# A recurrent block on one core: the bias moves from a matmul into the tanh, x is streamed, and the order of fillers, start and tail changes

## The chip, the cores and the metric

The kernel runs on 1 core of one Trainium2 chip. The metric is the device time of the launch in microseconds, the median of 3 runs. Lower is better.

## What is computed

The input x has 8 sequences of 512 steps with 128 features. A recurrence runs over the 512 steps, and two layer norms and a gated feed-forward network follow it:

```python
u = x @ Wi.T + bi;  sp = x @ Ws.T + bs
def step(state, inp):                       # 512 times, one after the other
    u_t, sp_t = inp
    state = tanh(state @ A.T + u_t @ B.T) + sp_t
    return state, state @ C.T
x = layernorm(x + ys @ Wo.T + bo)
h = silu(x @ wg.T) * (x @ wu.T)             # HIDDEN = 384, weights int / 127
x = layernorm(x + h @ wd.T)
```

## The kernel before

The kernel keeps h = tanh(...) instead of the state, so that the state is h + sp. With that, the argument of the tanh of step t is A h(t-1) + BWi x(t) + AWs x(t-1) + z, where BWi and AWs are products of weights made on TensorE (PE) at the start, and z is a constant vector made of both biases.

The sequence is cut into 32 blocks of 16 steps. One step has 8 columns (the batch), so a block has 128 columns. The functions named `period(k, parity)` on each engine do the work around block k:

- PE's `chain_step` multiplies A with the last h (8 columns) onto what already lies in the PSUM bank `pre_even` or `pre_odd`. It waits for ScalarE's last tanh. `chain_tanh` on ScalarE (ACT, L205) waits for that matmul, reads the bank and writes h. The two alternate 512 times.
- Every product on PE is split by `by_columns` into four matmuls of 32 weight columns (L238); an fp32 product shows as 8 records of weight load and matmul.
- Between two chain steps PE has other work, a *filler*: one product of 128 columns per step. `mix_h`, `mix_x` and `mix_bias` make the attention output of a block, `pre_x`, `pre_prev_x` and `pre_bias` fill the next block's bank, `transpose_x1`, `gate`, `up`, `residual` and `down` are the feed-forward part. `keep_warm` (448 bf16 columns of a tile `warm` into a bank that nobody reads) stands ahead of the filler.
- `pre_bias` puts z, held as a 128x128 tile `z_wide`, into the bank by a product with the identity.
- VectorE (DVE) does the norms (`norm1`, `norm2`), the copy of the transposed x1 (L465) and the gating (`hidden`, L472 and L476); GpSimd (POOL) takes the inverse roots (L163) and copies x into `x_blk` (L170). SP stores each block.

The order is written out by hand: step i of a block has the filler that `period` gives to i. PE's blocks 0 to 3 and 30 to 31 are straight code, blocks 4 to 29 are a loop over pairs of blocks. x comes in two transfers, 2 blocks on ACT's queue and the other 30 on SP's.

ACT's chain and PE's side of it are these lines:

```python
nc.scalar.activation(h[:, parity, i * BATCH:(i + 1) * BATCH],
                     pre[parity][:, i * BATCH:(i + 1) * BATCH], TANH).then_inc(h_ready, 1)
...
pe.wait_ge(h_ready, k * STEPS + i)
by_columns(pre[parity][:, at:at + BATCH], A_T, rhs, start=False, stop=True).then_inc(z_ready, 1)
```

Of the kernel before, what the change touches and what calls it, by code (L numbers as in the profile page):

```python
# [26 lines left out]
STEPS = 16  # L27
# [6 lines left out]
X_CHUNKS = [(0, 2 * BLK), (2 * BLK, SEQ * BATCH)]  # L34
TAIL_WARM = 8
# [4 lines left out]
def post_ln_recurrent_block(nc, x_t, w_chain, w_out, bo_row, w_gate_up, w_down, out):  # L40
# [5 lines left out]
    with ctx:  # L46
# [48 lines left out]
        warm_ps = bank("warm_ps")  # L95

# [6 lines left out]
        wc_loaded, wo_loaded, ffn_loaded = sem("wc_loaded"), sem("wo_loaded"), sem("ffn_loaded")  # L103
        x_loaded = [sem(f"x_loaded{i}") for i in range(len(X_CHUNKS))]
        warm_ready = sem("warm_ready")
# [16 lines left out]
        y_ready = sem("y_ready")  # L122
# [9 lines left out]
        @block.sync  # L132
        def _(sp):
            sp.dma_start(wc[:], w_chain[:, :]).then_inc(wc_loaded, 16)
            sp.dma_start(wo[:], w_out[:, :]).then_inc(wo_loaded, 16)
            sp.dma_start(bo_rows[:], bo_row[:, :].broadcast_to([BLK, D])).then_inc(wo_loaded, 16)
            a, b = X_CHUNKS[1]
            sp.dma_start(x_sb[:, a:b], x_t[:, a:b]).then_inc(x_loaded[1], 16)

            def store(k, parity):  # L140
                sp.wait_ge(y_ready, k + 1)
                sp.dma_start(out[bass.ds(k * BLK, BLK), :], y[:, parity, :]).then_inc(y_stored[parity], 16)

            with nc.sync.Fori(0, NBLK // 2) as j:
                store(j * 2, 0)
                store(j * 2 + 1, 1)
            for parity in range(2):
                sp.wait_ge(y_stored[parity], 16 * (NBLK // 2))

        @block.gpsimd  # L150
        def _(pool):
# [35 lines left out]
            with nc.gpsimd.Fori(1, NBLK // 2 - 1) as j:  # L187
                period(j * 2, 0)
                period(j * 2 + 1, 1)
# [7 lines left out]
        def _(act):  # L197
            a, b = X_CHUNKS[0]
            act.dma_start(x_sb[:, a:b], x_t[:, a:b]).then_inc(x_loaded[0], 16)
# [14 lines left out]
            def period(k, parity, ffn=True):  # L214
                for i in range(STEPS):
# [4 lines left out]
            period(0, 0, ffn=False)  # L220
# [5 lines left out]
            period(LAST, 1)  # L226
            for j in range(HT):
                gate_tanh(LAST, j, gate_ps=last_gate[j], tile=j)


        @block.tensor
        def _(pe):
# [21 lines left out]
            def pre_prev_x(k, parity):  # L254
                by_columns(pre[parity][:, 0:BLK], AWs_T, x_blk[:, parity, 0:BLK],
                           start=False, stop=False)

            def pre_bias(parity):
                by_columns(pre[parity][:, 0:BLK], ident[:], z_wide[:], start=False, stop=True)
# [84 lines left out]


            pe.wait_ge(wc_loaded, 16)
            by_columns(gate_ps[:, 0:D], Wi, B_T, start=True, stop=True).then_inc(products, 1)
            by_columns(up_ps[:, 0:D], Ws, A_T, start=True, stop=True).then_inc(products, 1)
            pe.wait_ge(wide_ready, 2)
            by_columns(pre[0][:, 0:BLK], B_T, bi_wide[:], start=True, stop=False)  # L350
            by_columns(pre[0][:, BATCH:BLK], A_T, bs_wide[:, 0:BLK - BATCH], start=False, stop=False)
            pe.wait_ge(folded, 1)
            pe.wait_ge(x_loaded[0], 16)
            by_columns(pre[0][:, 0:BLK], BWi_T, x_sb[:, 0:BLK], start=False, stop=False)
            pe.wait_ge(folded, 2)
            by_columns(pre[0][:, BATCH:BLK], AWs_T, x_sb[:, 0:BLK - BATCH], start=False, stop=True).then_inc(z_ready, 1)

            for i in range(1, STEPS):
                chain_step(0, i, 0)
                keep_warm(WARM // 2 if i in (11, 15) else WARM)  # L360
                if i in (6, 7, 10, 12, 13, 14):
                    keep_warm(192)
# [4 lines left out]
                if i == 3:  # L367
                    pe.wait_ge(consts_ready, 2)
                    by_columns(mix_ps[:, 0:BLK], A_T, bs_wide[:], start=True, stop=False)
                if i == 4:  # L370
                    by_columns(mix_ps[:, 0:BLK], B_T, bi_wide[:], start=False, stop=True).then_inc(products, 1)
                if i == 5:
                    pe.wait_ge(wo_loaded, 32)
                    by_columns(gate_ps[:, 0:D], C, Wo_T, start=True, stop=True).then_inc(products, 1)
                if i == 8:
                    pe.wait_ge(folded, 3)
                    pre_bias(1)
                if i == 9:
                    pe.wait_ge(folded, 4)
                    by_columns(up_ps[:, 0:D], Ws, WoC_T[:], start=True, stop=True).then_inc(products, 1)  # L380
                if i == 11:
                    by_columns(down_ps[:, 0:D], bs_wide[:], WoC_T[:], start=True, stop=True).then_inc(products, 1)
            pe.wait_ge(folded, 6)
            mix_bias()
            mix_x(0, 0)

            pe.wait_ge(x_loaded[1], 16)
            pe.wait_ge(weights_ready, 2)
            period(1, 1, ffn_down=0)
            period(2, 0, ffn_down=1)  # L390
            period(3, 1)
# [8 lines left out]
            keep_warm(512)  # L400
            residual(LAST - 1)
# [18 lines left out]
        def _(dve):  # L420
# [71 lines left out]
            def norm2(k, parity, stored=None):  # L492

                dve.wait_ge(down_ready, k + 1)
# [4 lines left out]
                ln_out(y[:, parity, :], v, 1, root2(k), y_ready)  # L499

            nc.vector.memset(warm[:], 0.0).then_inc(warm_ready, 1)  # L501

            dve.wait_ge(consts_ready, 2)
            dve.wait_ge(wc_loaded, 16)
            nc.vector.tensor_scalar(bi_wide[:], ones[:], bi_col, None, ALU.mult).then_inc(wide_ready, 1)
            nc.vector.tensor_scalar(bs_wide[:], ones[:], bs_col, None, ALU.mult).then_inc(wide_ready, 1)
            dve.wait_ge(products, 1)
            nc.vector.tensor_copy(BWi_T, gate_ps[:, 0:D]).then_inc(folded, 1)
            dve.wait_ge(products, 2)
            nc.vector.tensor_copy(AWs_T, up_ps[:, 0:D]).then_inc(folded, 1)  # L510
            dve.wait_ge(products, 3)
            nc.vector.tensor_copy(z_wide[:], mix_ps[:, 0:BLK]).then_inc(folded, 1)
            dve.wait_ge(products, 4)
            nc.vector.tensor_copy(WoC_T[:], gate_ps[:, 0:D]).then_inc(folded, 1)
            dve.wait_ge(products, 5)
            nc.vector.tensor_tensor(mix_x_T[:], ident[:], up_ps[:, 0:D], ALU.add).then_inc(folded, 1)
            dve.wait_ge(products, 6)
# [40 lines left out]
            dve.wait_ge(down_ready, LAST)  # L558
# [6 lines left out]
            ln_out(y[:, 0, :], w, 1, root2(LAST - 1), y_ready)  # L565
# [36 lines left out]
```

## Time and profile before

| | us |
|---|---|
| median of 3 runs | 304.58 (303.89 to 305.21) |
| the profiled execution | 304.31 |
| its span, first to last instruction | 302.3 |
| PE busy | 292.4 (97%) |
| ACT busy | 108.3 (36%) |
| DVE busy | 109.3 (36%) |
| POOL busy | 43.9 (15%) |
| granted TensorE clock, share of full | 0.994 |

PE's busy time holds the `keep_warm` products, 186.4 us of it, so its share says little about useful work. The span leaves out 2.0 us of the launch. All times below count from the span's start.

### The profile page before, as it was taken

To read this page: it belongs to the slowest core of one execution; us is meant where nothing else is said; L and a number is where in the kernel's file an instruction comes from. 1 tells how busy PE (TensorE), PEld (TensorE's weight loads), DVE (VectorE), ACT (ScalarE), POOL (GpSimd) and SP (SyncE) were. 2 spreads that over 40 slices of the span, in tenths; PEclk is the share of its full clock that TensorE was granted. 3 is DMA by queue.
4 is the path that set the end of the run, shared out by engine and by line. 5 is a ranking of instruction groups with operands and counts; after the bars stand their busy time and mean duration, and the time that the engine had idled before them with its cause. 6 is when DMAs were issued, how large, how long until landed. Compare 5 with 4: busy or idle time off the path is not lost.

```text
span 302.3 us, 23840 instructions
## 1 busy us (share of the span) xinstructions
PE 292.4 (97%) x10536; PEld 189.9 (63%) x10536; DVE 109.3 (36%) x367; ACT 108.3 (36%) x609; POOL 43.9 (15%) x103
## 2 busy tenths in 40 slices
PE   7799998999999999999999999999999999999994
PEld 4456665666666666666666666666666666666563
DVE  1123323333324333433343343324333433343343
ACT  1233332333333333333333333333333333333320
POOL 1011111011111101111110111111101111110120
PEclk9889999999999999999999999999999999999999
DMA  6500000000000000000000000000000000000000
GB/s 195 226 2 7 14 12 6 13 11 9 9 9 0 9 9 9 9 9 9 9 0 9 9 9 9 9 9 0 9 9 9 9 9 9 9 0 13 13 13 17
DMA packets 5639, 5.61 MB, mean 19 GB/s; under 512 B 624, under 2 KB 5232, under 8 KB 5488
## 3 DMA queue, kind: packets, MB, share of 16 engines
q1 hardware_dynamic: 5184, 4.53, 4.7%
q10 hardware_dynamic: 432, 0.72, 0.7%
q8 instruction: 21, 0.34, 0.5%
q14 instruction: 2, 0.02, 0.0%
HBM read 3.15 MB, written 2.10 MB: 17 GB/s over the span
## 4 chain that ended last, share of the span: by engine, by line
PE 94%; issue 3%; DMA 1%; DVE 1%; ACT 0%; POOLq 0%; POOL 0%; DVEq 0%
PE warm_ps L238 33%; PE pre_even L238 14%; PE pre_odd L238 14%; PE down_ps L238 9%; PE gate_ps L238 7%; PE mix_ps L238 7%; PE up_ps L238 7%; PE x1T_ps L238 2%; DMA wc<-w_chain 1%; ACT h L205 0%; POOLq L46 0%; DVE gt L472 0%; DVE hid L476 0%; POOL rs L163 0%; DVE y L445 0%
## 5 line engine op out<-in xcount | busy, mean ns | idle before, releaser
L238 PE MATMUL warm_ps<-warm 128*32 128x448 bf16 (+3 forms) x2032 | 186.4, 353 | 1.4 <-DVE warm L501 1.2
L205 ACT ACTIVATE h<-pre_even 128x8 f32<-128x8 f32 x256 | 45.3, 177 | 94.3 <-PE pre_even L238 94.3
L205 ACT ACTIVATE h<-pre_odd 128x8 f32<-128x8 f32 x256 | 45.3, 177 | 87.1 <-PE pre_odd L238 87.1
L163 POOL TENSOR_TENSOR rs<-rs,minus_half 128x1 f32<-128x1 f32 x64 | 35.1, 548 | 234.6 <-DVE rs L441 234.6
L238 PE MATMUL pre_even<-h,wc 128*32 128x8 f32 x2040 | 64.4, 187 | 1.3 <-issue 1.0
L238 PEld LDWEIGHTS pre_even<-h,wc 128*32 128x32 f32 x2040 | 41.3, 108 | 38.0 <-ACT h L205 5.8
L238 PE MATMUL pre_odd<-h,wc 128*32 128x8 f32 x2048 | 64.2, 186 | 0.3
L238 PEld LDWEIGHTS pre_odd<-h,wc 128*32 128x32 f32 x2048 | 40.9, 108 | 36.4 <-ACT h L205 2.8
L238 PEld LDWEIGHTS warm_ps<-warm 128*32 128x32 bf16 x2032 | 60.9, 100 | 3.5 <-issue 1.4
L472 DVE SCALAR_TENSOR_TENSOR gt<-th,gate_ps 128x384 f32<-128x384 f32 x31 | 17.2, 554 | 61.9 <-ACT th L211 61.9
L238 PE MATMUL down_ps<-wd,hid 128*32 128x128 f32 x768 | 38.1, 271 | 0.5 <-DVE hid L476 0.5
L238 PE MATMUL gate_ps<-x_T,wgu 128*32 128x128 f32 x752 | 38.0, 271 | 0.0
L238 PE MATMUL up_ps<-x_T,wgu 128*32 128x128 f32 x752 | 37.7, 271 | 0.0
L465 DVE COPY x_T<-x1T_ps 128x128 f32<-128x128 f32 x32 | 9.3, 292 | 60.7 <-PE x1T_ps L238 60.7
L238 PEld LDWEIGHTS gate_ps<-x_T,wgu 128*32 128x32 f32 x752 | 24.2, 108 | 5.6
L238 PEld LDWEIGHTS down_ps<-wd,hid 128*32 128x32 f32 x768 | 24.4, 108 | 5.4 <-DVE hid L476 0.8
L238 PEld LDWEIGHTS up_ps<-x_T,wgu 128*32 128x32 f32 x752 | 24.2, 108 | 5.6
L211 ACT ACTIVATE th<-gate_ps 128x128 f32<-128x128 f32 x94 | 25.6, 272 | 0.0
L445 DVE TENSOR_SCALAR x<-mix_ps,mv,rs 128x128 f32<-128x128 f32 x32 | 13.1, 409 | 20.6 <-POOL rs L163 20.6
L445 DVE TENSOR_SCALAR y<-down_ps,mv,rs 128x128 f32<-128x128 f32 x32 | 13.1, 409 | 20.6 <-POOL rs L163 20.6
L476 DVE TENSOR_TENSOR hid<-gt,up_ps 128x384 f32<-128x384 f32 x31 | 17.2, 554 | 1.1
L437 DVE BATCH_NORM_AGGREGATE mv<-stats 128x2 f32<-128x6 f32 x64 | 11.7, 182 | 6.0
(78 smaller groups left out, 222.5 us busy)
## 6 DMA issues: line engine op xcount, KB each, us to landing
out<-y SPq DMA_DIRECT2D x32, 64.0 KB, 1.5
x_sb<-x_t SPq DMA_DIRECT2D x1, 1920.0 KB, 11.1
wgu_int<-w_gate_up ACTq DMA_DIRECT2D x1, 384.0 KB, 4.6
wc<-w_chain SPq DMA_DIRECT2D x1, 257.0 KB, 3.7
wd_int<-w_down ACTq DMA_DIRECT2D x1, 192.0 KB, 6.4
x_sb<-x_t ACTq DMA_DIRECT2D x1, 128.0 KB, 3.9
wo<-w_out SPq DMA_DIRECT2D x1, 128.0 KB, 3.9
bo_rows<-bo_row SPq DMA_DIRECT2D x1, 64.0 KB, 6.2
```

Source lines behind the costliest of these rows:

```text
L163: nc.gpsimd.tensor_tensor(rs[:, n, 1:2], rs[:, n, 0:1], minus_half[:], ALU.pow).then_inc(root_ready, 1)
L205: nc.scalar.activation(h[:, parity, i * BATCH:(i + 1) * BATCH], pre[parity][:, i * BATCH:(i + 1) * BATCH], TANH).then_inc(h_ready, 1)
L211: nc.scalar.activation(th[:, j, :], gate_ps[:, j * BLK:(j + 1) * BLK], TANH, scale=0.5).then_inc(th_ready, 1)
L238: last = mm(out[c:c + WIDE], weights[:, c:c + WIDE], moving, start=start, stop=stop, skip_group_check=True)
L437: return signal(nc.vector.bn_aggr(mv[:, n, :], stats[:, n, :]))
L445: nc.vector.tensor_scalar(dst, v, mv[:, n, 0:1], rs[:, n, 1:2], ALU.subtract, ALU.mult).then_inc(done, 1)
L465: nc.vector.tensor_copy(x1_T[:], x1T_ps[:, 0:BLK]).then_inc(x1T_copied, 1)
L472: gated = signal(nc.vector.scalar_tensor_tensor(out=gt[:], in0=th[:], scalar=1.0, in1=tiles(gate_ps), op0=ALU.add, op1=ALU.mult))
L476: nc.vector.tensor_tensor(hid[:], gt[:], tiles(up_ps), ALU.mult).then_inc(hid_ready, 1)
```

## The change

- **Bias.** `z_wide`, `bi_wide` and `pre_bias` go. A tile `bias` [128, 2] holds the bias of the first step and that of all others. Every `chain_tanh` now passes a [128, 1] column of it as `bias`; before, the bias was the constant 0.
- **x and the weights at the start.** `w_chain` comes in three transfers, x as 2 blocks, 4 blocks and then 13 pairs issued on SP between the stores. The first step has a small product of its own, 8 columns into `first_ps`. ACT waits for the first bias column ahead of its first tanh.
- **Fillers.** Each of the 16 steps of a block has `keep_warm` and one filler. The extra short `keep_warm` products go. `warm` becomes a constant of the program, one value read again for all 512 columns.
- **Loop.** PE's blocks 1 to 30 are one loop over 15 pairs. In the first pass `residual` and `down` work on cleared tiles, so the counts of `down_ready`, `down_free` and `hid_ready` shift by one or two.
- **Tail.** The last block has its own order, with gate and up one step earlier and ACT's gate tanhs two steps earlier; `residual(LAST - 1)` moves ahead of the end; 4 instead of 8 `keep_warm` products stand ahead of the last transpose; the last store is cut in two halves, on SP and ACT.

```diff
-TAIL_WARM = 8
+AHEAD = 6
+TAIL_WARM = 4
...
-        z_wide = sb("z_wide", [D, BLK])
-        bs_wide, bi_wide = sb("bs_wide", [D, BLK]), sb("bi_wide", [D, BLK])
+        bias = sb("bias", [D, 2])
+        first_bias, step_bias = bias[:, 0:1], bias[:, 1:2]
...
-        warm = sb("warm", [128, 512], mybir.dt.bfloat16)
+        warm = nc.const_aps.tensor(1.0, [128, 512], mybir.dt.bfloat16)
...
-            sp.dma_start(wc[:], w_chain[:, :]).then_inc(wc_loaded, 16)
+            sp.dma_start(wc[:, D:3 * D], w_chain[:, D:3 * D]).then_inc(bw_loaded, 16)
+            sp.dma_start(wc[:, 3 * D:4 * D + 2], w_chain[:, 3 * D:4 * D + 2]).then_inc(ws_loaded, 16)
...
-            sp.dma_start(x_sb[:, a:b], x_t[:, a:b]).then_inc(x_loaded[1], 16)
+            sp.dma_start(x_sb[:, 2 * BLK:AHEAD * BLK], x_t[:, 2 * BLK:AHEAD * BLK]).then_inc(x_streamed, 16)
...
+            def load_pair(j):
+
+                sp.wait_ge(x_streamed, (j + 1) * 16)
+                at = bass.ds((j * 2 + AHEAD) * BLK, 2 * BLK)
+                sp.dma_start(x_sb[:, at], x_t[:, at]).then_inc(x_streamed, 16)
...
-                                     TANH).then_inc(h_ready, 1)
+                                     TANH, bias=step_bias).then_inc(h_ready, 1)
...
-                    if ffn and 13 <= i < 13 + HT:
-                        gate_tanh(k - 1, i - 13)
+                    if gates_at and gates_at <= i < gates_at + HT:
+                        gate_tanh(k - 1, i - gates_at)
...
+            act.wait_ge(folded, 2)
+            act.wait_ge(z_ready, 1)
+            nc.scalar.activation(h[:, 0, 0:BATCH], first_ps[:, 0:BATCH], TANH,
+                                 bias=first_bias).then_inc(h_ready, 1)
+            act.wait_ge(folded, 4)
...
-            period(LAST, 1)
+            period(LAST, 1, gates_at=11)
...
-            def residual(k, first=False):
-                if not first:
-                    pe.wait_ge(y_ready, k)
+            def residual(k):
+                pe.wait_ge(down_free, k + 2)
                 by_columns(down_ps[:, 0:D], x1_T[:], ident[:], start=True, stop=False)
             def down(k, j, tile=0):
-                pe.wait_ge(hid_ready, k + 1 + tile)
+                pe.wait_ge(hid_ready, k + 2 + tile)
                 last = by_columns(down_ps[:, 0:D], hid[:, j, :], wd[:, j * D:(j + 1) * D],
                                   start=False, stop=(j == HT - 1))
                 if j == HT - 1:
                     last.then_inc(down_ready, 1)
-            def period(k, parity, ffn_down=2, nxt=True):
+            def period(k, parity):
                 for i in range(STEPS):
                     chain_step(k, i, parity)
-                    if i != 8:
-                        keep_warm(WARM)
-                    if not ffn_down and 4 <= i < 8:
-                        keep_warm(192)
+                    keep_warm(WARM)
                     if i == 0:
                         mix_h(1 - parity)
-                    if i == 1 and nxt:
+                    if i == 1:
+                        residual(k - 2)
+                    if 2 <= i < 2 + HT:
+                        down(k - 2, i - 2)
+                    if i == 5:
                         pre_x(k + 1, 1 - parity)
-                    if i == 2 and nxt:
+                    if i == 6:
                         pre_prev_x(k + 1, 1 - parity)
-                    if i == 3 and nxt:
-                        pre_bias(1 - parity)
-                    if i == 4 and ffn_down:
-                        residual(k - 2, first=(ffn_down == 1))
-                    if 5 <= i < 5 + HT and ffn_down:
-                        down(k - 2, i - 5)
+                    if i == 7:
+                        transpose_x1(k - 1, 1 - parity)
                     if i == 8:
-                        transpose_x1(k - 1, 1 - parity)
                         mix_bias()
-                    if i == 9:
+                    if 9 <= i < 9 + HT:
+                        gate(k - 1, i - 9)
+                    if 12 <= i < 12 + HT:
+                        up(i - 12)
+                    if i == STEPS - 1:
                         mix_x(k, parity)
-                    if 10 <= i < 10 + HT:
-                        gate(k - 1, i - 10)
-                    if 13 <= i < 13 + HT:
-                        up(i - 13)
-            pe.wait_ge(warm_ready, 1)
...
-            with nc.tensor.Fori(2, NBLK // 2 - 1) as j:
-                period(j * 2, 0)
+            with nc.tensor.Fori(0, NBLK // 2 - 1) as j:
                 period(j * 2 + 1, 1)
-            period(LAST - 1, 0)
-            period(LAST, 1, nxt=False)
+                period(j * 2 + 2, 0)
+            last_period()
```

## Rows read from the trace of the kernel before

**Rows 1.** The page: the chain that ended last, share of the span by engine

```profile
PE 94%; issue 3%; DMA 1%; DVE 1%; ACT 0%; POOLq 0%; POOL 0%; DVEq 0%
```

**Rows 2.** Timeline, steps of block 31: start us, duration us, engine line operation, [idle before <-releaser]

```profile
282.44 0.37 PE L238 MATMUL warm_ps<-warm 128*32 128x448 bf16 x4
...
282.62 0.40 PE L238 MATMUL mix_ps<-WoC_T,h 128*32 128x128 f32 x8
...
282.89 0.25 PE L238 MATMUL pre_odd<-h,wc 128*32 128x8 f32 x8
...
283.21 0.18 ACT L205 ACTIVATE h<-pre_odd 128x8 f32<-128x8 f32 x1 [0.37 <-PE pre_odd L238]
283.44 0.16 PEld L238 LDWEIGHTS pre_odd<-h,wc 128*32 128x32 f32 x8 [0.37 <-ACT h L205]
...
283.75 0.18 ACT L205 ACTIVATE h<-pre_odd 128x8 f32<-128x8 f32 x1 [0.37 <-PE pre_odd L238]
```

**Rows 3.** Windows of one block each (0, 4, 5, 6): length, PE, PEld, DVE, ACT, POOL busy, clock, DMA share, GB/s

```profile
7.07:18.60 11.53, 9.52 (x300) 5.96 (x304) 1.90 (x6) 2.83 (x16) 0.00 (x0) 0.85 0.41 172
...
45.10:55.25 10.15, 9.19 (x332) 5.96 (x328) 3.31 (x12) 3.34 (x19) 1.34 (x3) 1.00 0.04 11
55.25:64.55 9.30, 9.18 (x332) 6.05 (x328) 3.36 (x12) 3.34 (x20) 1.34 (x3) 1.00 0.05 12
64.55:73.26 8.71, 8.71 (x332) 5.76 (x328) 3.30 (x12) 3.34 (x20) 1.34 (x3) 1.00 0.03 8
```

**Rows 4.** Groups by form, ACT and DVE: xcount, busy us, mean ns, idle before

```profile
L205 ACT ACTIVATE h<-pre_odd 128x8 f32<-128x8 f32 x256 | 45.3, 177 | 87.1 <-PE pre_odd L238 87.1
L205 ACT ACT_TABLE_LOAD x1 | 1.3, 1283 | 2.2 <-issue 2.2
L445 DVE TENSOR_SCALAR x<-mix_ps,mv,rs 128x128 f32<-128x128 f32 x32 | 13.1, 409 | 20.6 <-POOL rs L163 20.6
L465 DVE COPY x_T<-x1T_ps 128x128 f32<-128x128 f32 x32 | 9.3, 292 | 60.7 <-PE x1T_ps L238 60.7
L521 DVE TENSOR_SCALAR wgu<-wgu_int 128x768 f32<-128x768 int32 x1 | 0.6, 555 | 0.0
L523 DVE TENSOR_SCALAR wd<-wd_int 128x384 f32<-128x384 int32 x1 | 0.4, 355 | 0.0
L506 DVE TENSOR_SCALAR bs_wide<-ones,wc 128x128 f32<-128x128 f32 x1 | 0.3, 313 | 0.0
L505 DVE TENSOR_SCALAR bi_wide<-ones,wc 128x128 f32<-128x128 f32 x1 | 0.3, 287 | 3.4 <-DMA wc<-w_chain 3.4
```

**Rows 5.** Timeline of the start, up to the first tanh

```profile
1.25 2.67 PE L238 MATMUL warm_ps<-warm 128*32 128x496 bf16 x24 [1.25 <-DVE warm L501]
...
4.51 0.66 PE L238 MATMUL gate_ps<-wc 128*32 128x128 f32 x8 [0.59 <-DMA wc<-w_chain]
...
7.07 0.18 ACT L205 ACTIVATE h<-pre_even 128x8 f32<-128x8 f32 x1 [3.58 <-PE pre_even L238]
```

**Rows 6.** The chain in order of time, in block 0: start us, us, what

```profile
11.78 1.75 issue
```

**Rows 7.** The page, DMA issues: KB each, median us to landing (issued at 2.18 and 1.72)

```profile
x_sb<-x_t SPq DMA_DIRECT2D x1, 1920.0 KB, 11.1
...
bo_rows<-bo_row SPq DMA_DIRECT2D x1, 64.0 KB, 6.2
```

**Rows 8.** Timeline of the tail, after the last h, which starts at 290.83

```profile
291.80 0.55 DVE L476 TENSOR_TENSOR hid<-gt,up_ps 128x384 f32<-128x384 f32 x1
292.27 0.29 DVE L431 BATCH_NORM_STATS2 stats<-mix_ps 128x6 f32<-128x128 f32 x1
...
293.09 1.91 PE L238 MATMUL warm_ps<-warm 128*32 128x512 bf16 x32
...
293.77 0.38 DVE L445 TENSOR_SCALAR x<-mix_ps,mv,rs 128x128 f32<-128x128 f32 x1
...
294.60 0.35 PEld L238 LDWEIGHTS x1T_ps<-ident,x 128*32 128x32 f32 x8
```

More of the change, by code:

```diff
@@ L71, in post_ln_recurrent_block @@
         mix_x_T = sb("mix_x_T", [D, D])
-        z_wide = sb("z_wide", [D, BLK])
-        bs_wide, bi_wide = sb("bs_wide", [D, BLK]), sb("bi_wide", [D, BLK])
+        bias = sb("bias", [D, 2])
+        first_bias, step_bias = bias[:, 0:1], bias[:, 1:2]
+        bs_wide = sb("bs_wide", [D, BLK])
         out_rows = sb("out_rows", [BLK, D])
-        warm = sb("warm", [128, 512], mybir.dt.bfloat16)
+        warm = nc.const_aps.tensor(1.0, [128, 512], mybir.dt.bfloat16)
         ones = sb("ones", [128, BLK])
@@ L95, in post_ln_recurrent_block @@
         warm_ps = bank("warm_ps")
+        first_ps = x1T_ps
         last_gate = [pre[0], pre[1], gate_ps]
         last_up = [up_ps, x1T_ps, mix_ps]
-        wc_loaded, wo_loaded, ffn_loaded = sem("wc_loaded"), sem("wo_loaded"), sem("ffn_loaded")
-        x_loaded = [sem(f"x_loaded{i}") for i in range(len(X_CHUNKS))]
-        warm_ready = sem("warm_ready")
+        bw_loaded, ws_loaded, a_loaded = sem("bw_loaded"), sem("ws_loaded"), sem("a_loaded")
+        wo_loaded, ffn_loaded = sem("wo_loaded"), sem("ffn_loaded")
+        x_loaded, x_streamed = sem("x_loaded"), sem("x_streamed")
         consts_ready = sem("consts_ready")
@@ L212, in gate_tanh, with period @@
                                      scale=0.5).then_inc(th_ready, 1)
-            def period(k, parity, ffn=True):
-                for i in range(STEPS):
+            def period(k, parity, gates_at=12, first=0):
+                for i in range(first, STEPS):
                     chain_tanh(k, i, parity)
-                    if ffn and 13 <= i < 13 + HT:
-                        gate_tanh(k - 1, i - 13)
-            period(0, 0, ffn=False)
+                    if gates_at and gates_at <= i < gates_at + HT:
[5 more added lines that the diff above has]
+            act.wait_ge(folded, 4)
+            period(0, 0, gates_at=None, first=1)
             period(1, 1)
@@ L225, in _ @@
             period(LAST - 1, 0)
-            period(LAST, 1)
+            period(LAST, 1, gates_at=11)
             for j in range(HT):
                 gate_tanh(LAST, j, gate_ps=last_gate[j], tile=j)
+            act.wait_ge(down_free, LAST + 3)
+            act.dma_start(out[LAST * BLK + BLK // 2:SEQ * BATCH, :], y[BLK // 2:BLK, 1, :]).then_inc(y_stored[1], 16)
         @block.tensor
@@ L255, in pre_prev_x @@
                 by_columns(pre[parity][:, 0:BLK], AWs_T, x_blk[:, parity, 0:BLK],
-                           start=False, stop=False)
-            def pre_bias(parity):
-                by_columns(pre[parity][:, 0:BLK], ident[:], z_wide[:], start=False, stop=True)
+                           start=False, stop=True)
             def keep_warm(columns):
@@ new lines, in period, with last_period @@
+                    if i == STEPS - 1:
+                        mix_x(k, parity)
+            def last_period():
+                for i in range(STEPS):
+                    chain_step(LAST, i, 1)
+                    keep_warm(WARM)
+                    if i == 0:
+                        mix_h(0)
+                    if i == 1:
+                        residual(LAST - 2)
+                    if 2 <= i < 2 + HT:
+                        down(LAST - 2, i - 2)
+                    if i == 6:
+                        transpose_x1(LAST - 1, 0)
+                    if i == 7:
+                        mix_bias()
+                    if 8 <= i < 8 + HT:
+                        gate(LAST - 1, i - 8)
+                    if 11 <= i < 11 + HT:
+                        up(i - 11)
+                    if i == 14:
+                        mix_x(LAST, 1)
+                    if i == 15:
+                        residual(LAST - 1)
@@ L341, in _ @@
             for _ in range(6):
                 keep_warm(496)
-            pe.wait_ge(wc_loaded, 16)
+            pe.wait_ge(bw_loaded, 16)
             by_columns(gate_ps[:, 0:D], Wi, B_T, start=True, stop=True).then_inc(products, 1)
+            pe.wait_ge(ws_loaded, 16)
+            by_columns(down_ps[:, 0:1], B_T, bi_col, start=True, stop=True).then_inc(products, 1)
+            pe.wait_ge(a_loaded, 16)
             by_columns(up_ps[:, 0:D], Ws, A_T, start=True, stop=True).then_inc(products, 1)
-            pe.wait_ge(wide_ready, 2)
@@ L350, in _ @@
-            by_columns(pre[0][:, 0:BLK], B_T, bi_wide[:], start=True, stop=False)
-            by_columns(pre[0][:, BATCH:BLK], A_T, bs_wide[:, 0:BLK - BATCH], start=False, stop=False)
             pe.wait_ge(folded, 1)
[L353 to L356, printed above, removed]
+            pe.wait_ge(x_loaded, 16)
@@ new lines, in _ @@
+            by_columns(first_ps[:, 0:BATCH], BWi_T, x_sb[:, 0:BATCH], start=True, stop=True).then_inc(z_ready, 1)
+            by_columns(mix_ps[:, 0:1], B_T, bi_col, start=True, stop=False)
+            by_columns(mix_ps[:, 0:1], A_T, bs_col, start=False, stop=True).then_inc(products, 1)
+            by_columns(pre[0][:, BATCH:BLK], BWi_T, x_sb[:, BATCH:BLK], start=True, stop=False)
+            pe.wait_ge(folded, 3)
+            by_columns(pre[0][:, BATCH:BLK], AWs_T, x_sb[:, 0:BLK - BATCH], start=False, stop=True)
@@ L358, in _ @@
             for i in range(1, STEPS):
                 chain_step(0, i, 0)
-                keep_warm(WARM // 2 if i in (11, 15) else WARM)
-                if i in (6, 7, 10, 12, 13, 14):
-                    keep_warm(192)
+                keep_warm(WARM)
                 if i == 1:
@@ L366, in _ @@
                     pre_prev_x(1, 1)
-                if i == 3:
-                    pe.wait_ge(consts_ready, 2)
-                    by_columns(mix_ps[:, 0:BLK], A_T, bs_wide[:], start=True, stop=False)
                 if i == 4:
-                    by_columns(mix_ps[:, 0:BLK], B_T, bi_wide[:], start=False, stop=True).then_inc(products, 1)
-                if i == 5:
                     pe.wait_ge(wo_loaded, 32)
                     by_columns(gate_ps[:, 0:D], C, Wo_T, start=True, stop=True).then_inc(products, 1)
[L375 to L379, printed above, removed]
+                if i == 6:
+                    pe.wait_ge(folded, 5)
                     by_columns(up_ps[:, 0:D], Ws, WoC_T[:], start=True, stop=True).then_inc(products, 1)
-                if i == 11:
+                if i == 7:
+                    pe.wait_ge(wide_ready, 1)
                     by_columns(down_ps[:, 0:D], bs_wide[:], WoC_T[:], start=True, stop=True).then_inc(products, 1)
[L383 to L387, printed above, removed]
-            pe.wait_ge(weights_ready, 2)
-            period(1, 1, ffn_down=0)
-            period(2, 0, ffn_down=1)
-            period(3, 1)
-            with nc.tensor.Fori(2, NBLK // 2 - 1) as j:
-                period(j * 2, 0)
+                if i == 12:
+                    pe.wait_ge(folded, 7)
+                    mix_bias()
+                if i == 15:
+                    mix_x(0, 0)
+            pe.wait_ge(weights_ready, 2)
+            with nc.tensor.Fori(0, NBLK // 2 - 1) as j:
                 period(j * 2 + 1, 1)
-            period(LAST - 1, 0)
-            period(LAST, 1, nxt=False)
+                period(j * 2 + 2, 0)
+            last_period()
             pe.wait_ge(h_ready, SEQ)
             mix_h(1)
-            keep_warm(512)
-            residual(LAST - 1)
             for j in range(HT):
@@ L498, in norm2 @@
                     dve.wait_ge(y_stored[parity], stored * 16)
[L499 to L506, printed above, removed]
+                ln_out(y[:, parity, :], v, 1, root2(k), down_free)
             dve.wait_ge(products, 1)
@@ L509, in _ @@
             dve.wait_ge(products, 2)
+            nc.vector.tensor_copy(first_bias, down_ps[:, 0:1]).then_inc(folded, 1)
+            dve.wait_ge(products, 3)
             nc.vector.tensor_copy(AWs_T, up_ps[:, 0:D]).then_inc(folded, 1)
-            dve.wait_ge(products, 3)
-            nc.vector.tensor_copy(z_wide[:], mix_ps[:, 0:BLK]).then_inc(folded, 1)
             dve.wait_ge(products, 4)
+            nc.vector.tensor_copy(step_bias, mix_ps[:, 0:1]).then_inc(folded, 1)
+            dve.wait_ge(consts_ready, 2)
+            dve.wait_ge(ws_loaded, 16)
+            nc.vector.tensor_scalar(bs_wide[:], ones[:], bs_col, None, ALU.mult).then_inc(wide_ready, 1)
+            nc.vector.memset(x1_T[:], 0.0).then_inc(down_free, 2)
+            nc.vector.memset(hid[:], 0.0).then_inc(hid_ready, 1)
+            dve.wait_ge(products, 5)
             nc.vector.tensor_copy(WoC_T[:], gate_ps[:, 0:D]).then_inc(folded, 1)
-            dve.wait_ge(products, 5)
+            dve.wait_ge(products, 6)
             nc.vector.tensor_tensor(mix_x_T[:], ident[:], up_ps[:, 0:D], ALU.add).then_inc(folded, 1)
-            dve.wait_ge(products, 6)
+            dve.wait_ge(products, 7)
             dve.wait_ge(wo_loaded, 32)
```

39 lines of the change are left out of this document (23 added, 16 removed).

## The prediction, made before the changed kernel was run

> **What bounds the kernel now.** I first read the page's chain of work that ended last: PE has 94% of it [rows 1]. That alone misleads, because PE's queue holds `keep_warm` work that would give way. So I went to the timeline of single steps. In a step whose only filler is `keep_warm`, PE stands idle 0.37 us until ACT's tanh is done, ACT stands idle 0.37 us until PE's chain product is done, and the tanhs start 0.54 us apart [rows 2]. The loop PE, tanh, PE is the bound. In a loaded step the warm product takes PE 0.18 us (282.44 to 282.62) and the filler the 0.27 us until the next chain product starts at 282.89 [rows 2]. Loaded and unloaded steps are equally long, so the fillers are hidden. The windows by block give the pitch: an undisturbed block is 8.71 us, 0.5444 us a step [rows 3].
>
> The profiled span then reads as four terms. The first tanh starts at 7.07 [rows 5]. The last starts at 290.83 [rows 8], 511 pitches later: 511 x 0.5444 = 278.2. The difference of the two starts is 283.76, so 5.56 us of stalls lie between: 2.82 in block 0, 1.44 in block 4, 0.59 in block 5 [rows 3], 0.7 in smaller pieces elsewhere. The tail is 302.30 - 290.83 = 11.47. The launch adds 304.31 - 302.3 = 2.0, and the median of the runs is 0.27 above the profiled one.
>
> **The bias in the tanh.** This is the edit that counts, since whatever it adds to one tanh is paid 511 times. What it takes away is worth nothing here: `pre_bias` was one filler of 16 per block, under cover of the tanh. What it adds is a column operand, one value per partition that ACT must read, in each of the 512 chain tanhs. The trace has no such tanh: the 177 ns of [rows 4] are with a constant. The nearest rows are DVE's. The norm's output, 128 columns from PSUM with two column operands (mv and rs), takes 409 ns, a plain copy of the same size 292: 117 ns more. From SBUF, the two weight conversions with constants give 200 ns for 384 columns, so 128 columns would take 355 - 133 = 222 ns; `bs_wide` and `bi_wide`, the same size with one column operand, take 313 and 287: 91 and 65 ns more [rows 4].
>
> So the bounds are nothing (if the operand is read while ACT waits) and 117 ns, and the one-operand rows say 65 to 91. The cost is a latency, not a rate, and it depends little on the number of operands. I take the mean of the three, 91 ns. I take it in full, because the tanh starts only when PE's product is there and is 0.18 us long alone; nothing else of ACT runs into it that could hide a read. The pitch becomes 0.6354, and 511 x 0.6354 = 324.7, or 46.5 us more.
>
> The Trainium skill, ScalarE: Activation LUTs, section What ACT_TABLE_LOAD costs, states that an ACTIVATE with immediate scale and bias takes 186 ns plus 0.833 per column, and that each [128,1] pointer operand adds about 93 ns. For 8 columns that is 193, near this trace's 177 [rows 4]; the pointer's part no row here shows on ACT. An estimate with its 93 ns would put the median at 344.6.
>
> **The start.** PE's six warm products end at 3.92 and waited until 1.25 for a memset [rows 5]; with the constant tile they can start at about 0.8 and end at 3.5. The first transfer is half as large, so the first product starts near 3.5 instead of 4.51 [rows 5]. It takes 0.66 [rows 5], its copy 0.29 [rows 4], and the copy of the first bias column follows behind it on DVE: about 4.6. Now ACT's wait for that column stands ahead of its first tanh, and the table load stands directly at that tanh. Before, it ran at 2.2, hidden; now I expect 1.28 us of it [rows 4] behind the wait: 5.9, first tanh at 5.95. The bounds are 5.2 (the load runs early) and 7.1 (nothing gained).
>
> **The stalls.** In block 0 PE runs dry for 1.75 us from 11.78 with nothing to wait for [rows 6], and it comes back at 13.53. The large x transfer, issued at 2.18, lands at 13.3 [rows 7]. I read the stall as a fetch of program code behind it, with a slower clock afterwards (0.85 in that block [rows 3]). With 256 KB in place of 1920 it goes. Later, blocks 4 and 5 are the first pass of PE's loop; the second pass, block 6, is the same code without a stall [rows 3]. So new code arrives at one step per (10.15 + 9.30) / 32 = 0.608 us. At a pitch of 0.635 that is fast enough, and the first pass, now blocks 1 and 2, hides it. The new order could stall PE in block 0 for `wo_loaded`: the bo transfer landed at 1.72 + 6.2 = 7.9 [rows 7], and the product that needs it comes at about 8.2. I leave 0.3 for all stalls; the bounds are 0 and 2.5.
>
> **The block order.** Each new wait has cover. `hid` of a block ends at 292.35, 1.5 us after the block's last tanh starts [rows 8], which is 0.98 after the next block's first; one step earlier it is 0.43. `down` now stands at step 2, 1.04 after that tanh by the filler's place [rows 2], so 0.6 is left; were that gone, each block would lose the difference, with `chain_step` queued behind `down` on PE. The x1 of a block is needed at step 7 instead of 8, which the step gained on DVE pays for. `mix_x` at step 15 holds back POOL's copy of x by 6 steps; it has 5 steps until `pre_x`, for 0.3 us. The x pairs go through SP between two stores, 13 of them; SP waits there for the pair before, issued some 17 us earlier, against the 6.2 us that the slowest small transfer took [rows 7]. Nothing for all of these.
>
> **The tail.** Counted from the start T of the last tanh: before, statistics start at T + 1.44 since DVE was still at `hid` until 292.35, x1 is written from T + 2.94 to T + 3.32, and the transpose starts at T + 3.77, because PE is still in its eight warm products until 295.00 [rows 8]. After: `hid` is done earlier, h ends at T + 0.27, the product adds 0.47, statistics start at T + 0.81, x1 at T + 2.21 (1.4 later; 0.1 of the old 1.5 was DVE's other work), ends at T + 2.61, transpose at T + 2.66. The rest, 302.30 - 294.60 = 7.70, stays; halving the last store I count at nothing (0 to 0.3 less). Tail 10.36, 1.1 less.
>
> **Sum.** 5.95 + 324.7 + 0.3 + 10.36 = 341.3 of span, 343.3 with the launch, 343.6 as a median: 13% slower.
>
> **The rivals.**
> - *The column operand costs nothing*, read while ACT waits its 0.37 us [rows 2]. Then the other edits decide: 5.95 + 278.2 + 2.5 of stalls (the first pass of the loop stalls as before, 2.0, plus 0.5) + 10.27 = 296.9, median 299.2, faster by 1.8%. For it speaks the idle time; against it, that DVE's norm also waits (20.6 us over 32, 0.64 each [rows 4]) and still shows the longer duration. It decides below (304.58 - 299.2) / 511 = 0.011 us per tanh.
> - *It costs in part*, 25 to 60 ns: 312 to 330. Nothing in the rows lies there.
> - *The constant tile reads at half rate*, the same word for 448 columns. PE would need 0.18 more than its 0.45 for warm and filler besides 0.09 for the chain: 0.72 a step, and 5.95 + 368 + 10.4 + 2.3 = 387. No row speaks for it.
>
> **How the numbers follow.** The forecast 0.80, the free operand 0.13, the partial cost 0.04, the slow tile 0.03. The likeliest case's own range runs over 65 to 117 ns, 13.3 us to each side: 330 to 357, and I keep it as the range, since it leaves out 0.2. A change within 0.5% is about what cannot be told here; it needs a cost of 8 to 14 ns, 0.02, taken from the free and partial cases. Faster 0.13, slower 0.85.
>
> **What would show it.** The group of the chain tanhs near 270 ns instead of 177, with PE's wait for ACT longer by as much; blocks of 10.2 us; first tanh near 6, the table load just ahead of it; no stall near 12 us; the transpose of the last block 2.7 after the last tanh. A chain tanh of 177 ns, or one of 270 with a pitch of 0.545, would make the prediction wrong.

## The result, and the profile after

The changed kernel takes 343.92 us (median of 4 runs, 343.79 to 344.0) against 304.47 for the kernel before in the same set: ratio 1.1294, 95% interval 1.1269 to 1.1319. The forecast was 343.6, with a range of 330 to 357.

The groups on ACT, by form, are where it went; xcount, then busy us and mean ns, then idle before and its releaser:

```profile
L222 ACT ACTIVATE h<-pre_odd,bias 128x8 f32<-128x8 f32 x256 | 68.5, 268 | 86.3 <-PE pre_odd L262 86.3
L222 ACT ACTIVATE h<-pre_even,bias 128x8 f32<-128x8 f32 x255 | 68.3, 268 | 86.5 <-PE pre_even L262 86.5
L228 ACT ACTIVATE th<-gate_ps 128x128 f32<-128x128 f32 x94 | 25.3, 269 | 0.0
L239 ACT ACT_TABLE_LOAD x1 | 1.3, 1283 | 5.1 <-PE x1T_ps L262 5.1
```

A chain tanh takes 268 ns, before 177 [rows 4]: 91 ns more. Below, *pitch* is the time from the start of one chain tanh to the start of the next. The timeline of block 31 shows the same step as [rows 2]:

```profile
324.54 0.27 ACT L222 ACTIVATE h<-pre_odd,bias 128x8 f32<-128x8 f32 x1 [0.37 <-PE pre_odd L262]
324.86 0.16 PEld L262 LDWEIGHTS pre_odd<-h,wc 128*32 128x32 f32 x8 [0.23 <-ACT h L222]
...
324.94 0.37 PE L262 MATMUL warm_ps<-const-bfloat16-1.0 128*32 128x448 bf16 x4
325.18 0.27 ACT L222 ACTIVATE h<-pre_odd,bias 128x8 f32<-128x8 f32 x1 [0.37 <-PE pre_odd L262]
325.49 0.16 PEld L262 LDWEIGHTS pre_odd<-h,wc 128*32 128x32 f32 x8 [0.46 <-ACT h L222]
```

ACT still waits 0.37 us for PE's product, as before. PE's weight load waits 0.23 for the tanh after a loaded step, and 0.46 after one with `keep_warm` alone, 0.09 more than the 0.37 of before. The tanhs start 0.64 us apart. In the windows, blocks 0, 1, 2 and 6 (columns as in [rows 3]) then take:

```profile
6.43:16.66 10.23, 8.43 (x252) 4.06 (x256) 1.61 (x5) 4.28 (x16) 0.08 (x1) 1.00 0.10 35
16.66:26.84 10.18, 10.18 (x328) 5.50 (x324) 2.10 (x7) 4.79 (x19) 0.83 (x3) 1.00 0.02 5
26.84:37.02 10.18, 10.18 (x328) 5.54 (x324) 3.40 (x12) 4.78 (x20) 1.36 (x3) 1.00 0.08 23
67.55:77.73 10.18, 10.18 (x328) 5.54 (x324) 3.40 (x12) 4.79 (x19) 1.34 (x4) 1.00 0.07 19
```

Blocks 1 to 30 take 10.17 or 10.18 us, 0.636 a step. The first pass of the loop, blocks 1 and 2, no longer differs from the others, and block 0 has 0.05 of stall where it had 2.82 [rows 3]. So the new order and the x pairs between the stores cost nothing that shows. The start and the tail in the timeline answer to [rows 5] and [rows 8]:

```profile
0.83 2.67 PE L262 MATMUL warm_ps<-const-bfloat16-1.0 128*32 128x496 bf16 x24 [0.83 <-PEq L623]
...
3.65 0.66 PE L262 MATMUL gate_ps<-wc 128*32 128x128 f32 x8 [0.15 <-DMA wc<-w_chain]
...
5.13 1.28 ACT L239 ACT_TABLE_LOAD   x1 [5.13 <-PE x1T_ps L262]
...
6.43 0.27 ACT L239 ACTIVATE h<-x1T_ps,bias 128x8 f32<-128x8 f32 x1
```

```profile
331.54 0.27 ACT L222 ACTIVATE h<-pre_odd,bias 128x8 f32<-128x8 f32 x1 [0.37 <-PE pre_odd L262]
...
332.35 0.30 DVE L459 BATCH_NORM_STATS2 stats<-mix_ps 128x6 f32<-128x128 f32 x1 [0.47 <-PE mix_ps L262]
...
333.72 0.41 DVE L473 TENSOR_SCALAR x<-mix_ps,mv,rs 128x128 f32<-128x128 f32 x1 [0.20 <-POOL rs L178]
...
334.18 0.16 PEld L262 LDWEIGHTS x1T_ps<-ident,x 128*32 128x32 f32 x8 [0.87 <-DVE x L473]
```

The table load stands behind ACT's two waits, so also behind PE's first product, and delays the first tanh to 6.43. The last transpose starts 2.64 us after the last tanh, where it was 3.77.

### The profile page after: what moved, and what is told of

The parts are those of the page before. It is cut to its first block, busy times and chain, and to the rows that moved or that the text cites. A ratio compares the mean times of both kernels' runs of the same rounds, so it can differ in the third digit from the quotient of the medians.

```text
span 342.1 us, 23662 instructions
## 1 busy us (share of the span) xinstructions
PE 333.6 (97%) x10384; PEld 181.2 (53%) x10384; DVE 112.0 (33%) x368; ACT 154.6 (45%) x609; POOL 45.4 (13%) x103
## 4 chain that ended last, share of the span: by engine, by line
PE 95%; issue 1%; ACT 1%; DMA 1%; DVE 0%; POOL 0%; POOLq 0%; DVEq 0%; ACTq 0%
PE warm_ps L262 30%; PE pre_odd L262 18%; PE pre_even L262 18%; PE down_ps L262 8%; PE mix_ps L262 6%; PE gate_ps L262 6%; PE up_ps L262 6%; PE x1T_ps L262 2%; DMA wc<-w_chain 1%; ACT h L222 1%; ACT L239 0%; POOL rs L178 0%; POOLq L46 0%; DVE x L473 0%; DVE y L473 0%
## 5 line engine op out<-in xcount | busy, mean ns | idle before, releaser
L262 PE MATMUL warm_ps<-const-bfloat16-1.0 128*32 128x448 bf16 (+2 forms) x2096 | 193.4, 353 | 0.8 <-PEq L623 0.8
L222 ACT ACTIVATE h<-pre_odd,bias 128x8 f32<-128x8 f32 x256 | 68.5, 268 | 86.3 <-PE pre_odd L262 86.3
L222 ACT ACTIVATE h<-pre_even,bias 128x8 f32<-128x8 f32 x255 | 68.3, 268 | 86.5 <-PE pre_even L262 86.5
L262 PEld LDWEIGHTS pre_even<-h,wc 128*32 128x32 f32 x2040 | 40.1, 108 | 62.2 <-ACT h L222 60.9
L262 PE MATMUL pre_even<-h,wc 128*32 128x8 f32 x2040 | 63.4, 186 | 2.5 <-ACT h L222 1.5
L262 PEld LDWEIGHTS warm_ps<-const-bfloat16-1.0 128*32 128x32 bf16 x2096 | 62.5, 99 | 1.9 <-issue 1.7
L262 PE MATMUL down_ps<-wd,hid 128*32 128x128 f32 x792 | 38.8, 271 | 0.0
L185 POOL COPY x_blk<-x_sb 128x136 f32 (+1 forms) x31 | 9.2, 298 | 122.9 <-PE mix_ps L262 115.8
```

What stands on the lines that cost most here:

```text
L185: nc.gpsimd.tensor_copy(x_blk[:, parity, :], x_sb[:, bass.ds(k * BLK - BATCH, BATCH + BLK)]).then_inc(x_blk_ready, 1)
L262: last = mm(out[c:c + WIDE], weights[:, c:c + WIDE], moving, start=start, stop=stop, skip_group_check=True)
```

## The experiments

Each was compared with runs of the kernel before on the same chip, whose medians there were 304.6 to 304.9. Ratios are to these.

**The operand alone, in the kernel before.**

```diff
-                                     TANH).then_inc(h_ready, 1)
+                                     TANH, bias=zero[:]).then_inc(h_ready, 1)
```

`zero` is a [128, 1] tile that DVE clears first; ACT waits for it once.

> The kernel before, with one edit: every chain tanh takes a [128, 1] column of zeros as its bias in place of the constant 0; the result stays that of before. Theory 1 (the column operand adds its latency to the chain): chain tanh 268 ns instead of 177, pitch 0.636 instead of 0.5444, so 304.5 + 511 x 0.091 = 351, less 2 to 3 us because code now arrives fast enough in blocks 2 to 5: 348 to 349. Theory 2 (the longer pitch of the changed kernel comes from the new order of fillers or the constant tile): 304.5, unchanged.

Measured: 347.2 (346.36 to 347.46), ratio 1.1368 (1.1283 to 1.1453).

```profile
L207 ACT ACTIVATE h<-pre_odd,zero 128x8 f32<-128x8 f32 x256 | 68.4, 267 | 86.7 <-PE pre_odd L241 86.7
L207 ACT ACT_TABLE_LOAD x1 | 1.3, 1283 | 6.9 <-PE pre_even L241 6.9
```

The tanh and the pitch (0.636) are those of the changed kernel. So the operand accounts for the loss without any other edit. The time is 1 us below the 348 to 349 expected: from the first to the last tanh the trace has 333.87 - 8.24 = 325.63 us, so only 0.5 us of stalls over 511 pitches, where the kernel before had 5.56. The longer pitch costs 47 us and gives back 5 us of stalls, not 2 to 3. The table load moved behind ACT's waits here too (6.9 us idle before it, 2.2 in [rows 4]), and the first tanh with it, from 7.07 to 8.24. This kernel has two waits ahead of its first tanh; the kernel before has one, and its load ran at 2.2.

**The changed kernel without the operand.**

```diff
-                                     TANH, bias=step_bias).then_inc(h_ready, 1)
+                                     TANH).then_inc(h_ready, 1)
```

> The changed kernel with the constant bias in all chain tanhs but the first; it leaves the bias of the other 511 steps out, with no product in its place. Theory 1: pitch back at 0.5444, first pass of the loop stalls for code again by about 2 us; first tanh at 6.43 and tail 10.5 as in the changed kernel: 6.4 + 278.2 + 2.5 + 10.5 + 2.0 = 299.6. Theory 2: pitch stays at 0.636, 344. A third, PE as the bound at the shorter pitch because of one filler in each of the 16 steps: a pitch of 0.55 to 0.56, 303 to 308.

Measured: 298.83 (298.57 to 299.41), ratio 0.9798 (0.9725 to 0.9872). The windows of blocks 1, 2 and 3:

```profile
15.43:24.15 8.72, 8.72 (x328) 5.53 (x324) 2.01 (x7) 3.34 (x19) 0.86 (x2) 1.00 0.02 6
24.15:33.69 9.54, 9.03 (x328) 5.74 (x324) 3.44 (x12) 3.34 (x19) 1.40 (x3) 1.00 0.09 25
33.69:42.42 8.73, 8.73 (x328) 5.55 (x324) 3.34 (x12) 3.34 (x20) 1.39 (x3) 1.00 0.03 8
```

The pitch is back at 0.545 with one filler in each of 16 steps, so neither the new order nor the constant tile makes PE the bound. The operand costs 343.92 - 298.83 = 45.1 us. All other edits together are worth about 2% in this version, which leaves the bias of 511 steps out and so computes something else; the fifth experiment has them with the bias in place. The first pass stalls again at the short pitch, 0.8 us in block 2.

**The same operand off the chain.** The column of zeros goes to the gate tanhs of the kernel before:

```diff
-                                     scale=0.5).then_inc(th_ready, 1)
+                                     scale=0.5, bias=zero[:]).then_inc(th_ready, 1)
```

> The kernel before, with the column of zeros given to the 96 gate tanhs instead; the result stays that of before. If the operand costs only where the chain of PE and ACT runs through it: gate tanhs of 272 + 91 = 363 ns, and a time within 0.2 us of before, 304.5, plus at most 3 x 0.09 in the tail. If it costs ACT's sequencer a stall wherever it stands, the chain tanh behind each gate tanh is late, up to 96 x 0.09 = 8.6 us: 313.

Measured: 306.33 (304.34 to 307.99), ratio 1.0046 (1.001 to 1.0081).

```profile
L213 ACT ACTIVATE th<-gate_ps,zero 128x128 f32<-128x128 f32 x94 | 34.0, 361 | 0.0
L207 ACT ACTIVATE h<-pre_odd 128x8 f32<-128x8 f32 x256 | 45.4, 177 | 85.1 <-PE pre_odd L241 80.1
```

The gate tanhs grew from 272 to 361 ns, 94 times, and the chain tanhs kept their pitch of 0.545. The 8.6 us of the rival are not there. The time is 1.5 us above before, though, and the interval leaves out 1, where at most 0.5 was expected. The first tanh accounts for 0.97 of it (8.04), again behind a moved table load and two waits. The tail, where the last three gate tanhs are waited for, is 305.18 - 293.49 = 11.69 instead of 11.47. The rest is not attributed; stalls in the first blocks differ from run to run. The same latency on the same engine costs nothing in the blocks where nothing waits for it.

**Two operands.**

```diff
-                                     TANH, bias=step_bias).then_inc(h_ready, 1)
+                                     TANH, bias=step_bias, scale=ones[:, 0:1]).then_inc(h_ready, 1)
```

> The changed kernel with a second column operand in each chain tanh but the first, a scale of ones; the result stays the same. If each operand adds its own latency: chain tanh 359 ns, 343.9 + 511 x 0.091 = 390.4. If the operands are read together, as the 117 ns for two on DVE against 65 to 91 for one suggest: tanh 268 to 294, 344 to 357.

Measured: 390.86 (390.62 to 391.75), ratio 1.2817 (1.2721 to 1.2914).

```profile
L222 ACT ACTIVATE h<-pre_odd,bias,ones 128x8 f32<-128x8 f32 x256 | 91.7, 358 | 86.6 <-PE pre_odd L263 86.6
```

The second operand adds 90 ns to the 91 of the first, and 46.9 us to the kernel. On ACT each column operand is paid by itself.

**The bias back on PE, in the changed kernel.** `z_wide` is made from the bias column, `pre_bias` stands in step 8 in place of that step's `keep_warm`, chain tanhs but the first take the constant; blocks 0 and 1 get their bias products ahead of the loop:

```diff
                     chain_step(k, i, parity)
-                    keep_warm(WARM)
+                    if i != 8:
+                        keep_warm(WARM)
...
                     if i == 8:
+                        pre_bias(1 - parity)
                         mix_bias()
```

> The changed kernel with the bias of all steps but the first back on PE: a tile of the bias column, spread over 128 columns, goes into each bank by a product with the identity, in step 8 in place of that step's keep_warm; chain tanhs take the constant again. The result is the whole one. Theory 1 (the operand in the tanh is the whole loss, the other edits are a gain): pitch 0.5446, the extra product hidden, 298.8 as without any bias, 1.8 to 2.0% faster than before. If the place for the product costs PE something now that every step has a filler: 299.5 to 303.

Measured: 300.55 (300.21 to 301.33), ratio 0.9857 (0.9828 to 0.9885). Nothing of the computation is left out, and it is 1.4% faster than the kernel before. That is 1.7 us above the version without the bias and not the 298.8 of the first theory; it lies in the 299.5 to 303 of the second. The pitch is 0.545. Windows of blocks 0, 1, 2 and 6 show the rest:

```profile
6.38:15.67 9.29, 8.22 (x260) 4.40 (x264) 1.77 (x6) 2.92 (x16) 0.00 (x0) 1.00 0.13 43
15.67:25.41 9.74, 9.37 (x332) 6.11 (x328) 2.01 (x7) 3.34 (x19) 0.86 (x2) 1.00 0.02 5
25.41:35.07 9.66, 9.05 (x330) 5.96 (x326) 3.54 (x12) 3.34 (x19) 1.40 (x3) 1.00 0.08 25
61.53:70.30 8.77, 8.77 (x330) 5.58 (x324) 3.43 (x12) 3.34 (x19) 1.39 (x3) 1.00 0.07 19
```

Blocks 0 to 2 hold 2.5 us of stalls, and some later passes of the loop take 8.77 to 8.87 instead of 8.72. From first to last tanh it is 282.0 us, 3.7 over 511 pitches; without the bias it was 279.83, 1.5 over. That the 8 more instructions in each block shift the loop against the pieces in which code arrives is only a guess; no run here tells.

**The table load drawn forward.** On top of that, a tanh of one column that nobody reads stands ahead of the waits for the first chain tanh, behind one wait of its own.

```diff
+            act.wait_ge(consts_ready, 1)
+            nc.scalar.activation(th[:, 0, 0:1], ones[:, 0:1], TANH)
             act.wait_ge(folded, 2)
```

> The kernel with the bias on PE, and a tanh of one column, whose result nobody reads, ahead of ACT's first wait. It draws the table load forward to 2.7 us. If the load behind the wait is what sets the first tanh: first tanh at 5.1 to 5.3 instead of 6.4 to 6.6, second at about 6.4 instead of 7.2, where PE's products for block 0 then bind, so 0.7 less: 298.1. If PE's products bind already: no change, 298.8.

Measured: 299.37 (299.24 to 300.9), ratio 0.9824 (0.9794 to 0.9855), 1.2 less than the run beside it.

```profile
2.71 1.28 ACT L239 ACT_TABLE_LOAD   x1 [2.71 <-issue]
...
5.07 0.27 ACT L242 ACTIVATE h<-x1T_ps,bias 128x8 f32<-128x8 f32 x1 [0.87 <-DVE prev_x_T L546]
...
5.78 0.41 PE L265 MATMUL pre_even<-z_wide,ident 128*32 128x120 f32 x8 [0.26 <-DVE z_wide L551]
...
6.38 0.18 ACT L223 ACTIVATE h<-pre_even 128x8 f32<-128x8 f32 x1 [1.05 <-PE pre_even L265]
```

The first tanh is 1.3 us earlier, at 5.07, the second 0.7, at 6.38, since it now waits for the bias product of block 0. All that follows hangs on the second, so the start explains the 0.7 us that were expected. The other 0.5 us of the medians is not explained: 6 runs of this version spread over 1.7 us.

**One store instead of two halves**, on top of that: the last block goes out by `store(LAST, 1)` on SP.

> The kernel with the bias on PE and the early table, with the last block stored by one transfer on SP instead of two halves on SP and ACT. If the halves cost issue time (0.53 and 0.56 us each against 0.33 for a whole one): the stretch from the last tanh to the end is 0.2 us shorter, 0.2 less than the run beside it. If half the data lands sooner: 0.1 to 0.3 more.

Measured: 299.2 (298.48 to 299.79), ratio 0.981 (0.9781 to 0.9839). From the last tanh to the end, windows of the version with halves and of this one:

```profile
287.53:298.04 10.51, 5.67 (x160) 3.81 (x152) 5.00 (x20) 0.89 (x4) 1.64 (x3) 0.98 0.05 14
```

```profile
287.56:297.50 9.94, 5.66 (x160) 3.80 (x152) 4.99 (x20) 0.89 (x4) 1.65 (x3) 0.90 0.05 15
```

In the profiles the stretch is 0.57 us shorter; the medians differ by 0.2, within their spread. In both traces y is complete 7.92 us after the last tanh, so all of the 0.57 lies in the store. This version has the lowest median of those that compute everything, though it is not clear of the one before it.

**keep_warm as one product** over 128 weight columns instead of four over 32, on top of that:

```diff
-                by_columns(warm_ps[:, 0:columns], warm[:, 0:128], warm[:, 0:columns], start=True, stop=True)
+                mm(warm_ps[:, 0:columns], warm[:, 0:128], warm[:, 0:columns], start=True, stop=True,
+                   skip_group_check=True)
```

> The kernel with the bias on PE, the early table and one store, with keep_warm as one product over all 128 weight columns instead of four over 32 each: 2 instructions instead of 8 in each step. If code fetch is what stalls the first pass of PE's loop: 34 instead of 40 instructions a step, no stall there, 0.8 us less than the run beside it. If the load of 128 weight columns cannot lie under the product before it, as those of 32 do, PE becomes the bound: a pitch of 0.56 to 0.65, 306 to 350.

Measured: 367.7 (367.57 to 368.05), ratio 1.2059 (1.2026 to 1.2091). The timeline of one step of block 8 or 9:

```profile
100.15 0.36 PE L286 MATMUL warm_ps<-const-bfloat16-1.0 128*128 128x448 bf16 x1
100.31 0.18 ACT L222 ACTIVATE h<-pre_even 128x8 f32<-128x8 f32 x1 [0.52 <-PE pre_even L262]
100.44 0.16 PEld L262 LDWEIGHTS gate_ps<-x_T,wgu 128*32 128x32 f32 x8 [0.20 <-issue]
```

The version with the four-way split shows the same stretch of a step so:

```profile
100.50 0.37 PE L262 MATMUL warm_ps<-const-bfloat16-1.0 128*32 128x448 bf16 x4
100.50 0.32 PEld L262 LDWEIGHTS gate_ps<-x_T,wgu 128*32 128x32 f32 x8
100.69 0.40 PE L262 MATMUL gate_ps<-x_T,wgu 128*32 128x128 f32 x8
```

With the split, the filler's weight loads start together with the warm product, and the filler 0.19 us after it. With one product, loads and filler start only 0.29 us after it, and the warm product itself starts 0.16 us after the chain product (99.99 to 100.15) instead of 0.09. Blocks take 10.98 us, 0.686 a step, and PE is the bound. Both are above what was expected (0.56 to 0.65, at most 350 us). The two delays add 0.17 us a step and the pitch grew by 0.14, so the slack of PE at the short pitch was some 0.03 us (an estimate from these rows). Whether code arrives fast enough with fewer instructions, the other question of this run, can't be told at this pitch.

**x late, in the kernel before.** 4 blocks of x at the start, the other 26 after 12 steps.

```diff
+            sp.dma_start(x_sb[:, a:6 * BLK], x_t[:, a:6 * BLK]).then_inc(x_loaded[1], 16)
+            sp.wait_ge(h_ready, 12)
+            sp.dma_start(x_sb[:, 6 * BLK:b], x_t[:, 6 * BLK:b]).then_inc(x_rest, 16)
...
+            pool.wait_ge(x_rest, 16)
```

> The kernel before, with the large x transfer cut: 4 blocks at the start, the other 26 blocks (1664 KB) issued once ACT has done 12 steps, at about 13 us. The result stays the same. If code fetch queued behind the x transfer makes the stall at 11.8: that stall falls from 2.1 us over the pitch to under 0.4, and a fetch under the late transfer, between 14 and 24 us, is late instead, with a stall of 1 to 2 us there; time 303 to 305. If the stall has nothing to do with x: it stays at 2.1 us in step 8 of block 0.

Measured: 303.93 (303.46 to 307.32), ratio 0.9996 (0.9961 to 1.0032). Windows of blocks 0 and 1, then the chain in order of time:

```profile
6.38:15.20 8.82, 8.53 (x300) 4.76 (x304) 1.90 (x6) 2.84 (x17) 0.00 (x0) 1.00 0.24 54
15.20:26.38 11.18, 9.03 (x316) 5.45 (x312) 1.50 (x6) 3.33 (x19) 1.16 (x3) 1.00 0.30 125
```

```profile
18.59 2.13 issue
```

Block 0 has lost its stall, and a stall of 2.1 us stands at 18.59, under the transfer that was issued at 12.58 and took 8.2. The 2.1 us are a little above the 1 to 2 expected. The stall follows the x transfer. A late bulk transfer only moves it. That it is a fetch of code fits the instruction queue of the profile (q8, pieces of 16 KB): in the kernel before and the three other variants with the whole transfer at the start, its first piece starts at 11.2 to 11.8 us, in this run at 7.6 and in the changed kernel at 8.1. Here the next starts at 11.4 and then none until 18.4. In the kernel before, the pieces behind the transfer came every 3.4 to 4.1 us. So the pieces are late while the large transfer runs; what in the transfer holds them up, no run here shows.

The clock accounts for part of block 0 in the kernel before. After the stall, with PE nearly idle for 1.9 us, its granted clock was 0.50, and the tanhs there stand 0.59 to 0.91 us apart:

```profile
13.60:16.00 2.40, 2.40 (x64) 1.95 (x68) 0.29 (x1) 0.53 (x3) 0.00 (x0) 0.50 0.04 7
```

In the gate-column run the stall of block 0 was 1.5 us at a clock of 1.00, and the tanhs behind it are 0.54 apart at once; the stall of this run, 2.1 us, left the clock at 1.00 too.

With x in pairs and the same short pitch, in the version with the constant bias, block 0 took 15.43 - 6.55 = 8.88 us: no such stall.

**Four warm products in the tail, in the kernel before** (`TAIL_WARM = 4`).

> The kernel before, with 4 instead of 8 keep_warm products ahead of the last transpose. If the eight hold the transpose back: it starts 0.05 us after x1 is written, 3.35 us after the start of the last tanh instead of 3.77, and the tail is 0.4 us shorter, 11.05 instead of 11.47; if the clock falls in the idle time instead, the products behind it are longer and the tail gains nothing.

Measured: 302.98 (302.1 to 304.59), ratio 0.9952 (0.9924 to 0.9981).

```profile
291.85 0.18 ACT L205 ACTIVATE h<-pre_odd 128x8 f32<-128x8 f32 x1 [0.20 <-PE pre_odd L238]
...
295.21 0.16 PEld L238 LDWEIGHTS x1T_ps<-ident,x 128*32 128x32 f32 x8 [0.56 <-DVE x L445]
```

The transpose starts 3.36 us after the last tanh, and the tail is 302.73 - 291.85 = 10.88 instead of 11.47, 0.2 shorter than expected. The 0.2 comes from how the transpose was read: in [rows 8] its weight load starts at 294.60, but its matmul only at 294.81, behind the warm products; here both start at 295.21. The eight warm products thus cost the tail 0.6 us. The medians differ by 1.6; the rest is not the tail's and is not explained.

## Why the prediction was right, point by point

| term, us | forecast | measured |
|---|---|---|
| first tanh | 5.95 | 6.43 |
| 511 pitches and stalls | 324.7 + 0.3 | 325.11 |
| tail | 10.36 | 10.58 |
| span | 341.3 | 342.1 |

- **The bias in the tanh** was sized at 91 ns from DVE's rows and is 91 ns. The path was right; that the size came out to the nanosecond was luck. It was the mean of three values of another engine, 65, 91 and 117, and the 117 was for two operands. That it is paid in full in each step is shown from both sides: the operand alone in the kernel before (347.2), and its removal from the changed kernel (298.83). The argument that ACT's idle 0.37 us hides nothing holds: it is still 0.37, and the pitch grew by (10.18 - 8.71) / 16 = 0.092.
- **One sentence of that step fell**: that the cost depends little on the number of operands. It came from 117 ns for two on DVE; on ACT two cost 181. It did enter the sum: with 117 / 2 = 58.5 per operand the mean is 71.5 ns, and the forecast would have been 10 us lower, 333.6. The right sentence gives the worse number.
- The Trainium skill (ScalarE: Activation LUTs, What ACT_TABLE_LOAD costs) states about 93 ns for each pointer operand. By that rule the estimate was 344.6; the measured 90 and 91 ns agree.
- **The start** was 0.48 too early. The forecast let the table load start behind the wait for the bias column, at 4.6. It starts behind both waits ahead of the first tanh, so after the first product, at 5.13. That the load sets the first tanh was right: drawn forward, the first tanh came 1.3 us earlier and the second 0.7.
- **The pitch and the stalls.** 511 x 0.6363 = 325.1 is 0.4 above the forecast's 324.7, and the stalls are about nothing instead of 0.3: two small misses that cancel. The x transfer carries the stall with it, and at a pitch of 0.636 the first pass of the loop has none, as forecast. At the short pitch it has 0.8 without the bias product, below the 2.0 of the rival's sum.
- **The tail's** transpose came at 2.64 for a forecast of 2.66. The rest is 342.12 - 334.18 = 7.94 against 7.70. The 7.70 was 0.2 too long, as the run with four warm products in the kernel before shows (7.52). The halved store, counted at nothing or a gain, was a loss: y is complete at 339.55, and 2.57 us follow, where 302.30 - 300.15 = 2.15 followed before. The medians of the runs with and without halves do not resolve it.
- **The rivals.** The free operand's time, 299.2, is near what the kernel does without the operand (298.83). Its terms were less good than the sum: of its 2.5 us of stalls 1.5 are there, the start was 0.6 later and the rest of the tail 0.2 longer than it had them. The condition of that rival, a free operand, did not hold. No slow tile: the pitch is 0.545 with it.

## What to carry to other kernels

In a loop through two engines, count what one instruction of the chain gains in latency before what it saves elsewhere: here a per-partition column in an activation of 8 columns cost half as much again as the activation (91 on 177 ns, 45 us in all), and the matmul under cover that it replaced at most 1.7 us. The same operand in an instruction off the chain cost nothing but the 0.2 us of the tail. Look at where the table load stands: with one wait ahead of the first tanh it ran at 2.2 us, with two it ran behind them in every kernel of this study; an activation that nobody reads, ahead of them, hides it.

## What the runs showed of the hardware beyond the forecast

- ACT pays each column operand by itself: 177 ns with none, 267 or 268 with one, 358 with two, for 8 columns; 272 and 361 for 128.
- Two halves of the last store, 32 KB each on two queues, landed 1.8 and 2.1 us after their issue; whole 64 KB stores take 1.5 at the median.
- Behind a bf16 product of 448 columns over 128 weight columns, the next fp32 loads of 32 columns started 0.29 us after it; with four products over 32 columns each they started together with it.
- 16 KB pieces of the instruction queue came late while a transfer of 1664 or 1920 KB ran (a gap of 7.0 us, where others are 3.4 to 4.1), and PE stood 1.8 to 2.1 us.
